# Head 3 of a four-head graph attention gets one mask above and one below zero

## The chip, the cores and the metric

The kernel runs on one core of one Trainium2 chip. The metric is device time in microseconds (us) of a whole execution. Three runs of the kernel before took 2867.06, 2867.73 and 2874.82 us (median 2867.73). The execution that the profiler recorded took 2861.78 us, of which 2860.0 us lie between its first and its last instruction.

## What is computed

Two layers over one graph of 8192 nodes with 128 features, whose adjacency matrix `adj` (8192 x 8192, of 0 and 1, about one in a thousand set) is used by both. The first is graph attention with four heads of 32 features, the second two rounds of a graph convolution. Cut to what matters:

```python
h = jnp.einsum('ni,hid->hnd', x, W)
s_dst = jnp.einsum('hnd,hd->hn', h, a_dst)
s_src = jnp.einsum('hnd,hd->hn', h, a_src)
energy = leaky_relu(s_src[:, :, None] + s_dst[:, None, :], 0.2)
attention = softmax(where(adj[None] > 0, energy, -9e15), axis=-1)
h_prime = einsum('hij,hjd->hid', attention, h)
```

Before the first layer and before the second the features are normalised and clipped at zero, and each layer's result is added to its input. The second layer is `relu(h @ w_self.T + (A @ h) @ w_neigh.T)`, twice.

## The kernel before, in words

The leaky ReLU has two slopes, so that the exponential of an energy is a product of a factor of the row and a factor of the column, with one pair of factors where the energy is above zero and another where it is below. Softmax over a row is then two masked sums: over the edges whose energy is above zero (the mask "above") and over the edges whose energy is not. The kernel holds each source node's features times its column factors in `X`, once per head for either sign: 33 columns (`HC`, 32 features and a one for the denominator) for above and 33 for below, each as a high and a low float16 part. TensorE multiplies masks by these columns.

Three stages follow one another: an input stage, the attention stage (the one that the change is in) and the graph stage. The attention stage works on 8 groups of 1024 destination nodes (8 planes of 128, index `k`), and in each group goes over 64 blocks of 128 source nodes (index `n`). A block `n` of a group passes three engines:

- ScalarE (ACT) compares, head by head, the 1024 row terms in `SN` with the block's column terms and writes a mask of one byte per pair (`compare` of `scalar`, L544). `act_heads` says how many heads ACT takes, 3 or 2 of the 4; VectorE (DVE) does the rest (`compare` of `vector`, L599).
- DVE clears in all four heads' masks what is no edge, with one bitwise "and" of 128x2048 16-bit words (`mask`, L611). The edges come out of packed bits: `unpack` (L581) makes the edges of 8 blocks (`CHUNK`) with 8 instructions of 128x512 words, two in each of four blocks. Masks lie in 4 slots (`SLOTS`), so that masks can be at most 4 blocks ahead of TensorE (`masks_free`).
- TensorE (PE) multiplies, for each plane: the plain edges by the below columns of all four heads (132 columns), high and low part, and each head's mask by its above and below columns (66 columns), high and low part (`product`, L503 and L504). The sums stay in 7 banks of PSUM for the whole group (`pieces` lays 48 places of 66 columns into them; in plane 1 the edges lie in two banks, and take four products of 66 columns).

At the group's end ACT and DVE copy the banks to `EV` (`copy_acc`, L564, L625, L627), and 11 DVE instructions (`epilogue`) turn the sums into the group's output; they stand among the next group's blocks by the table `EP_AT`. Below is had as edges minus mask, in the first of the 11.

Between blocks, PE also packs the adjacency of the next group's 8 tiles into bits (`Packing.pack`, L129: 8 products of 8 columns a unit, 8 units a tile; `PACK_AT` says at which block); GpSimd's queue loads the tiles, ACT keeps the packed words (`keep`, L136). The row terms `SN` of the next group are loaded by SyncE's queue (L453) once both engines have done the last compare of the group. PE and the others run the groups 0 to 6 in a loop and group 7 behind it (DVE: group 0 ahead, 1 to 6 in the loop, 7 behind).

Of the kernel before, what the change touches and what calls it, by code (L numbers as in the profile page):

```python
# [29 lines left out]
ALU = mybir.AluOpType  # L30
ACT = mybir.ActivationFunctionType
AX = mybir.AxisListType
F32 = mybir.dt.float32
# [28 lines left out]
CHUNK = 8  # L62
GW = PLANES * P
SLOTW = 2 * HC
SLOTS_A_BANK = 7
BANKW = SLOTS_A_BANK * SLOTW
# [4 lines left out]
PACK_AT = {7 * m + step: (m, (2 * step, 2 * step + 1)) for m in range(PLANES) for step in range(4)}  # L71
KEEP_AT = {7 * m + 7: m for m in range(PLANES)}
EP = 11
EP_AT = {3: 0, 6: 1, 10: 2, 13: 3, 14: 4, 15: 5, 16: 6, 18: 7, 22: 8, 26: 9, 30: 10}


def act_heads(n):

    return 3 if n % 5 in (1, 3) else 2


def pieces(k):

    s = 6 * k
    if s % SLOTS_A_BANK == SLOTS_A_BANK - 1:
        edges = [(None, s, 1), (None, s + 1, 1)]
    else:
        edges = [(None, s, 2)]
    return edges + [(h, s + 2 + h, 1) for h in range(HEADS)]
# [328 lines left out]
def attention_stage(nc, mem, packing, x, srow_dram, x1_dram):  # L418

    X, TB, NT, AB, MEAN, HMAX, PK = (mem[n] for n in ("X", "TB", "NT", "AB", "MEAN", "HMAX", "PK"))  # L420
    with ExitStack() as ctx:
# [3 lines left out]
        MK = sb("MK", [P, SLOTS, HEADS, GW], F8)  # L425
        SN = sb("SN", [P, HEADS, GW], F32)
        EV = sb("EV", [P, PLANES, HEADS + 2, SLOTW], F32)
        XG = sb("XG", [P, HEADS, PLANES, HD], F32)
        SM = sb("SM", [P, 2, PLANES, HEADS], F32)
        acc = [ctx.enter_context(nc.psum_tensor(f"acc{i}", [P, 512], F32)) for i in range(ACC_BANKS)]  # L430
        EVf = EV[:].rearrange("p k s x -> p (k s x)")
# [4 lines left out]
        gt_act, gt_dve = sem("gt_act"), sem("gt_dve")  # L436
        masks_ready = sem("masks_ready")
# [8 lines left out]

        def bank_width(b):
            return min(BANKW, PLANES * 6 * SLOTW - b * BANKW)

# [41 lines left out]
        @block.tensor  # L491
        def _(pe):
            def product(g, n, k, h, s, width, first):
                bank, col = s // SLOTS_A_BANK, s % SLOTS_A_BANK * SLOTW
                out = acc[bank][:, col:col + width * SLOTW]
                if h is None:
                    lhs = AU[:, n // CHUNK % 2, n % CHUNK, k, :].bitcast(F8)
                    heads = slice(0, HEADS) if width == 2 else slice(2 * (s - 6 * k), 2 * (s - 6 * k) + 2)
                    rhs = [X[:, n, part, heads, HC:2 * HC] for part in range(2)]
                else:  # L500
                    lhs = MK[:, n % SLOTS, h, k * P:(k + 1) * P]
                    rhs = [X[:, n, part, h, :] for part in range(2)]
                pe.matmul(out, lhs, rhs[0], start=first, stop=False, skip_group_check=True)  # L503
                return pe.matmul(out, lhs, rhs[1], start=False, stop=(n == NB - 1), skip_group_check=True)  # L504

            def group(g, packs):
                for n in range(NB):
                    if packs and n in PACK_AT:
                        m, units = PACK_AT[n]
                        for o in units:  # L510
                            packing.pack(pe, g * 8 + (8 + m), o)
                    pe.wait_ge(masks_ready, g * NB + (n + 1))
                    pe.sem_inc(waited, 1)
                    for k in range(PLANES):
                        for h, s, width in pieces(k):
                            bank = s // SLOTS_A_BANK
                            first = n == 0 and s % SLOTS_A_BANK == 0
                            if first:
                                if bank % 2 == 0:
                                    pe.wait_ge(ev_dve, g * 4 + (bank // 2 + 1))  # L520
                                else:
                                    pe.wait_ge(ev_act, g * 3 + (bank // 2 + 1))
                                pe.sem_inc(waited, 1)
                            mm = product(g, n, k, h, s, width, first)
                            if n == NB - 1 and (s + width) % SLOTS_A_BANK == 0:
                                mm.then_inc(acc_done, 1)
                    mm.then_inc(masks_free, 1)
# [4 lines left out]
            group(OCT - 1, False)  # L532

        @block.scalar
        def _(act):
# [17 lines left out]
            def steps(g, packs):  # L553
                for n in range(EARLY + 1, NB):
                    compare(g, n)
                    if packs and n in KEEP_AT:
                        m = KEEP_AT[n]
                        packing.keep(act, g * 8 + (8 + m), g + 1, 8 * m)

            def copy_acc(g):  # L560
                act.wait_ge(ep, g * EP + 1)
                for bank in (1, 3, 5):
                    act.wait_ge(acc_done, g * 6 + (bank + 1))
                    act.copy(EVf[:, bank * BANKW:bank * BANKW + bank_width(bank)], acc[bank][:, 0:bank_width(bank)]) \  # L564
                       .then_inc(ev_act, 1)

            act.sem_inc(ev_act, 3)
# [568 lines left out]
```

## Time and profile before

| | |
|---|---|
| median of three runs | 2867.73 us |
| the profiled execution, and its span | 2861.78 us, 2860.0 us |
| PE, DVE, ACT busy over the span | 2666.2, 2020.1, 1473.0 us |
| attention products (L503, L504), first and last | 153.4 us, 1853.0 us |
| graph stage's first load on the chain that ends last | 1872.03 us |

Busy time of matmuls is the union of their lifetimes, and each lives longer than the distance to the next: for one's price, the start of the next is to be read. On DVE and ACT as well an instruction begins a little before the one ahead of it ends. A wait's releaser "issue" stands for time in which the engine waited for nothing that the profile shows.

### The profile page before, as it was taken

How to read it: one execution, taken by the hardware profiler on the slowest of the kernel's cores; microseconds unless marked ns; L12 is line 12 of the kernel's file. 1: busy time of each engine (PE TensorE's matmuls, PEld its weight loads, DVE VectorE, ACT ScalarE, POOL GpSimd, SP SyncE). 2: the span in 40 equal slices, each digit the busy share in tenths (PEclk: the TensorE clock that was granted, in tenths of full speed). 3: DMA queues.
4: the chain of work that ended last, by engine and by line, in shares of the span. 5: the costliest groups of instructions: out<-in, count | busy, mean ns of one | idle time of the engine just before them, and what ended most of it. 6: DMA issues, size and time to landing. Idle time of an engine off the chain costs nothing. (4 is left out here: it accounts for less than half of the span.)

```text
span 2860.0 us, 117686 instructions
## 1 busy us (share of the span) xinstructions
PE 2666.2 (93%) x50825; PEld 2131.9 (75%) x50825; DVE 2020.1 (71%) x6603; ACT 1473.0 (52%) x1510; POOL 191.8 (7%) x266
## 2 busy tenths in 40 slices
PE   4589999989989999999999999979999999999999
PEld 4589999989989989989989999934444444444444
DVE  5777787788777788777777789777555556555554
ACT  3478877877877878877877888722000000000000
POOL 1111011111111101101101000000000000000000
PEclk9789999999999999999999999989999999999999
DMA  7765455455455445445545310020000000000000
GB/s 111 88 75 50 45 63 63 38 70 64 38 69 60 44 63 65 45 63 63 47 63 62 33 33 18 4 86 1 1 1 0 0 0 1 26 5 30 0 29 15
DMA packets 59501, 116.71 MB, mean 41 GB/s; under 512 B 6816, under 2 KB 16032, under 8 KB 59040
## 3 DMA queue, kind: packets, MB, share of 16 engines
q0 software_dynamic: 36864, 67.13, 27.2%
q1 hardware_dynamic: 22176, 42.54, 4.3%
q8 instruction: 399, 6.54, 0.9%
q14 instruction: 62, 0.51, 0.1%
HBM read 302.45 MB, written 8.52 MB: 109 GB/s over the span
## 5 line engine op out<-in xcount | busy, mean ns | idle before, releaser
L503 PE MATMUL acc<-X,MK 128*128 128x66 f16 x16384 | 1499.8, 194 | 31.3 <-issue 31.1
L544 ACT ACTIVATE MK<-SN,TB 128x1024 fp8e5<-128x1024 f32 x1232 | 1327.8, 1139 | 350.0 <-PE acc L504 311.3
L504 PE MATMUL acc<-X,MK 128*128 128x66 f16 x16384 | 1497.9, 193 | 2.8 <-issue 2.7
L503 PEld LDWEIGHTS acc<-X,MK 128*128 128x128 fp8e5 x16384 | 1250.3, 97 | 35.6 <-issue 35.6
L504 PEld LDWEIGHTS acc<-X,MK 128*128 128x128 fp8e5 x16384 | 1142.9, 98 | 3.9 <-issue 3.8
L503 PE MATMUL acc<-X,AU 128*128 128x132 f16 (+1 forms) x4608 | 932.2, 217 | 10.7 <-DVE MK L611 6.4
L504 PE MATMUL acc<-X,AU 128*128 128x132 f16 (+1 forms) x4608 | 931.1, 216 | 7.5 <-issue 7.3
L811 PE MATMUL sum<-ED,HS 128*128 128x512 fp8e5 x4096 | 891.6, 379 | 1.5 <-ACT HS L939 0.7
L611 DVE TENSOR_TENSOR MK<-MK,AU 128x2048 uint16<-128x2048 uint16 x512 | 626.5, 1224 | 294.5 <-ACT MK L544 286.8
L811 PEld LDWEIGHTS sum<-ED,HS 128*128 128x128 f16 x4096 | 400.9, 98 | 481.0 <-issue 6.4
L954 DVE TENSOR_SCALAR ED<-PK 128x128 uint16 (+1 forms) x4096 | 463.0, 189 | 373.2 <-PE sum L811 373.1
L599 DVE TENSOR_SCALAR MK<-SN,NT 128x1024 fp8e5<-128x1024 f32 x816 | 585.5, 748 | 66.9 <-DMA SN<-srow 53.4
L504 PEld LDWEIGHTS acc<-X,AU 128*128 128x128 fp8e5 x4608 | 431.1, 98 | 10.0 <-issue 9.7
L503 PEld LDWEIGHTS acc<-X,AU 128*128 128x128 fp8e5 x4608 | 429.1, 97 | 11.1 <-issue 10.6
L114 POOL DMA_DIRECT2D CA<-in_adj x256 | 190.7, 745 | 1415.1 <-PE PKP L129 1384.1
L129 PE MATMUL PKP<-PW,CA 128*128 128x8 bf16 x4096 | 171.4, 174 | 58.4 <-DMA CA<-in_adj 31.4
L933 ACT ACTIVATE NH<-sum,SC 128x512 f32<-128x512 f32 x16 | 10.6, 686 | 376.8 <-PE sum L811 366.5
L129 PEld LDWEIGHTS PKP<-PW,CA 128*128 128x128 fp8e5 x4096 | 157.7, 117 | 60.6 <-issue 60.2
L933 ACT ACTIVATE NH<-sum 128x512 f32<-128x512 f32 x16 | 9.1, 596 | 362.2 <-PE sum L811 351.0
L581 DVE TENSOR_SCALAR AU<-PK 128x512 uint16 (+1 forms) x504 | 121.2, 286 | 0.0
L939 ACT CAST HS<-bank 128x512 f16<-128x512 f32 x16 | 9.2, 588 | 95.4 <-PE bank L854 95.4
L136 ACT CAST PK<-PKP 128x512 f32 (+1 forms) x64 | 36.2, 565 | 36.8 <-PE PKP L129 36.8
(113 smaller groups left out, 672.4 us busy)
## 6 DMA issues: line engine op xcount, KB each, us to landing
CA<-in_adj POOLq DMA_DIRECT2D x256, 256.0 KB, 5.8
SN<-srow SPq DMA_DIRECT2D x32, 512.0 KB, 5.4
PK<-in_x SPq DMA_DIRECT2D x8, 512.0 KB, 11.6
XG<-in_x SPq DMA_DIRECT2D x8, 512.0 KB, 9.2
x<-XG SPq DMA_DIRECT2D x8, 512.0 KB, 6.6
H1T<-x SPq DMA_DIRECT2D x8, 512.0 KB, 6.5
XL<-x SPq DMA_DIRECT2D x16, 256.0 KB, 3.1
out<-XL SPq DMA_DIRECT2D x16, 256.0 KB, 3.1
```

Of the source, the lines that this page charges most:

```text
L114: pool.dma_start(self.CA[:, c, :], self.strips[T, c]).then_inc(self.strip_in[c], 16)
L129: mm = pe.matmul(self.PKP[:, o * PLANES + b, :], columns[:, b, :], self.PW[:], start=True, stop=True)
L136: act.copy(self.PK[:, ds(u, 1), :, ds(word, 8)].squeeze(1), self.PKP[:]).then_inc(self.pk_ready, 1)
L503: pe.matmul(out, lhs, rhs[0], start=first, stop=False, skip_group_check=True)
L504: return pe.matmul(out, lhs, rhs[1], start=False, stop=(n == NB - 1), skip_group_check=True)
L544: c = act.activation(MK[:, n % SLOTS, h, :], SN[:, h, :], ACT.Relu, bias=TB[:, n, h:h + 1], scale=BIG, saturate=False)
L581: dve.tensor_scalar(AU[:, q % 2, :, b, :], PK[:, ds(g, 1), CHUNK * q:CHUNK * q + CHUNK, :].squeeze(1), abs(6 - b), 0x4040, ALU.logical_shi ...
L599: c = dve.tensor_scalar(MK[:, n % SLOTS, h, :], SN[:, h, :], NT[:, n, h:h + 1], 2.0, ALU.is_gt, ALU.mult, saturate=False)
L611: dve.tensor_tensor(m, m, edges.unsqueeze(1).broadcast_to([P, HEADS, GW // 2]), ALU.bitwise_and) \
L811: mm = pe.matmul(acc[m][:], HS[:, n, part, :], edges, start=(n == 0 and part == 0), stop=(n == NB - 1 and part == 1))
L933: act.activation(NH[:, m % 2, :], acc[m][:], ACT.Copy, scale=scale).then_inc(nh_ready, 1)
L954: op = dve.tensor_scalar(ED[:, slot, :, b, :], PK[:, 2 * p:2 * p + 2, ds(n, 1), :].squeeze(2), abs(6 - b), 0x4040, ALU.logical_shift_left ...
```

## The change

Head 3 no longer gets its below sums as edges minus mask. DVE makes two masks for it, above (mask and edges) and below (above, exclusive or edges), which lies in a fifth place of the slot. PE multiplies the above mask by the above columns and the below mask by the below columns, 66 columns each as both parts (high, low) go through one product into two places; the edges are then multiplied by three heads' below columns (99 in the place of 132). The two parts of head 3 are added in a new first instruction of the epilogue.

With it go: the sums lie by planes (`home`; planes 0 to 5 a bank each, planes 6 and 7 in bank 6 with the rest in the ends of the others); `CHUNK` is 4 and an `unpack` is 128x256 words; ACT takes 3 heads in the blocks with `n % 5` of 0, 2, 4 (38 of 64 blocks; before, 1 and 3, 26 of 64); tiles are packed over six blocks in the place of four, one tile at the very head of a group, and behind it come the edge products of the group's first four blocks, ahead of any wait for masks; the last block goes through planes 6 and 7 first; PE and ACT run group 0 ahead of the loop.

```diff
-CHUNK = 8
+CHUNK = 4
+XH = HEADS - 1
+AW = XH * HC
-PACK_AT = {7 * m + step: (m, (2 * step, 2 * step + 1)) for m in range(PLANES) for step in range(4)}
+PACK_FIRST = {0: [(0, u) for u in range(8)]}
-    return 3 if n % 5 in (1, 3) else 2
+    return 3 if n % 5 in (0, 2, 4) else 2
...
-        MK = sb("MK", [P, SLOTS, HEADS, GW], F8)
+        MK = sb("MK", [P, SLOTS, HEADS + 1, GW], F8)
...
+            def edges_of(g, n, k):
+                place = home(k)[0]
+                if n == 0 and k == 0:
+                    pe.wait_ge(ev_dve, g * 5 + 5)
+                    pe.sem_inc(waited, 1)
+                edges = AU[:, n // CHUNK % 2, n % CHUNK, k, :].bitcast(F8)
+                add_to(place, n, edges, X[:, n, 0, 0:XH, HC:2 * HC], n == 0 and k < 7, False)
+                add_to(place, n, edges, X[:, n, 1, 0:XH, HC:2 * HC], False, n == NB - 1)
+            def heads_of(n, k):
+                slots, last = home(k)[1], n == NB - 1
+                for h in range(XH):
+                    mask = MK[:, n % SLOTS, h, k * P:(k + 1) * P]
+                    add_to(slots[h], n, mask, X[:, n, 0, h, :], False, False)
+                    add_to(slots[h], n, mask, X[:, n, 1, h, :], False, last)
+                add_to(slots[3], n, MK[:, n % SLOTS, XH, k * P:(k + 1) * P], X[:, n, :, XH, 0:HC], False, last)
+                return add_to(slots[4], n, MK[:, n % SLOTS, HEADS, k * P:(k + 1) * P], X[:, n, :, XH, HC:2 * HC], False, last)
             def group(g, packs):
                 for n in range(NB):
+                    for m, o in packs.get(n, ()):
+                        packing.pack(pe, g * 8 + (8 + m), o)
+                    if n == 0:
+                        pe.wait_ge(unpacked, g * (2 * NB) + PLANES)
+                        pe.sem_inc(waited, 1)
+                        for c in range(CHUNK):
+                            for k in range(PLANES):
+                                edges_of(g, c, k)
                     pe.wait_ge(masks_ready, g * NB + (n + 1))
...
-            with nc.tensor.Fori(0, OCT - 1) as g:
-                group(g, True)
+            group(0, {**PACK_AT, **PACK_LATER})
+            with nc.tensor.Fori(1, OCT - 1) as g:
+                group(g, {**PACK_AT, **PACK_FIRST})
...
-                dve.wait_ge(gt_dve, g * NB + (n + 1))
-                dve.wait_ge(gt_act, g * NB + (n + 1))
-                dve.tensor_tensor(m, m, edges.unsqueeze(1).broadcast_to([P, HEADS, GW // 2]), ALU.bitwise_and) \
-                   .then_inc(masks_ready, 1)
+                dve.wait_ge(gt_dve, g * NB + (n + 1))
+                dve.tensor_tensor(m[:, XH], m[:, XH], edges, ALU.bitwise_and).then_inc(above_ready, 1)
+                dve.wait_ge(gt_act, g * NB + (n + 1))
+                dve.tensor_tensor(m[:, 0:XH], m[:, 0:XH], edges.unsqueeze(1).broadcast_to([P, XH, GW // 2]), ALU.bitwise_and)
+                dve.wait_ge(above_ready, g * NB + (n + 1))
+                dve.tensor_tensor(m[:, HEADS], m[:, XH], edges, ALU.bitwise_xor).then_inc(masks_ready, 1)
...
+                for k in (1, 3, 5):
+                    dve.wait_ge(acc_done, g * 8 + (k + 3))
+                    dve.tensor_copy(EV[:, k, :], acc[:, k, 0:PLANEW]).then_inc(ev_dve, 1)
+                dve.tensor_copy(EV[:, 7, AW:AW + SLOTW], acc[:, 5, PLANEW:PLANEW + SLOTW]).then_inc(ev_dve, 1)
+                dve.wait_ge(ev_act, g * 5 + 10)
+                dve.tensor_copy(EV[:, 6, AW:PLANEW].rearrange("p (s x) -> p s x", x=SLOTW),
+                                acc[:, 0:5, PLANEW:PLANEW + SLOTW]).then_inc(ev_dve, 1)
...
+                    op = dve.tensor_tensor(split[:, :, 0], split[:, :, :, 0], split[:, :, :, 1], ALU.add)
```

On DVE, two blocks in a row of a group, one with two compares and one with one. Before: L599 compares, L611 clears the masks, L581 unpacks edges.

```order
L599 TENSOR_SCALAR MK<-SN,NT 128x1024 x2
L581 TENSOR_SCALAR AU<-PK 128x8x64 x2
L611 TENSOR_TENSOR MK<-MK,AU 128x2048
L599 TENSOR_SCALAR MK<-SN,NT 128x1024
L581 TENSOR_SCALAR AU<-PK 128x8x64 x2
```

Of the changed kernel, at the same place (L618 compares, L629 and L631 clear, L633 makes the below mask, L606 unpacks):

```order
L618 TENSOR_SCALAR MK<-SN,NT 128x1024 x2
L606 TENSOR_SCALAR AU<-PK 128x4x64 x4
L629 TENSOR_TENSOR MK<-MK,AU 128x512
L631 TENSOR_TENSOR MK<-MK,AU 128x1536
L633 TENSOR_TENSOR MK<-MK,AU 128x512
L618 TENSOR_SCALAR MK<-SN,NT 128x1024
L606 TENSOR_SCALAR AU<-PK 128x4x64 x4
```

One instruction of 2048 words became three of 512, 1536 and 512; the unpacks are as many words in twice as many instructions.

On PE, the head of a group in the loop. Before: packing of two units (L129), then for each plane edges (`AU`) and masks (`MK`).

```order
L530 UNCONDITIONAL_BRANCH
L530 ISA
L125 REGISTER_ALU
L129 MATMUL PKP<-PW,CA 128x8 x16
L512 ISA
L520 ISA
L503 MATMUL acc<-X,AU 128x132
L504 MATMUL acc<-X,AU 128x132
L503 MATMUL acc<-X,MK 128x66
L504 MATMUL acc<-X,MK 128x66
```

Of the changed kernel (L137 packs, L502 is every attention product):

```order
L551 UNCONDITIONAL_BRANCH
L551 ISA
L133 REGISTER_ALU
L137 MATMUL PKP<-PW,CA 128x8 x64
L530 ISA
L509 ISA
L502 MATMUL acc<-X,AU 128x99 x64
L535 ISA
L502 MATMUL acc<-X,MK 128x66 x64
```

A whole tile's packing and 64 edge products moved ahead of the first product that needs a mask; the loop's branch still stands ahead of all of them.

## Rows read from the trace of the kernel before

**Rows 1.** The page: busy times by engine, and the 40 slices of PE.

```profile
PE 2666.2 (93%) x50825; PEld 2131.9 (75%) x50825; DVE 2020.1 (71%) x6603; ACT 1473.0 (52%) x1510; POOL 191.8 (7%) x266
PE   4589999989989999999999999979999999999999
```

**Rows 2.** Busy time by stretch: PE, PEld, DVE, ACT, POOL; then PE's clock, DMA share, GB/s.

```profile
1021.00:1026.00 5.00, 4.80 (x80) 4.78 (x81) 4.76 (x6) 1.23 (x2) 0.77 (x1) 0.50 0.44 38
1022.00:1237.00 215.00, 206.16 (x5762) 204.74 (x5761) 169.80 (x246) 170.12 (x165) 25.34 (x32) 0.98 0.51 58
1666.20:1853.30 187.10, 187.04 (x5248) 186.91 (x5248) 165.19 (x236) 158.84 (x151) 0.00 (x0) 0.99 0.03 9
```

**Rows 3.** Timeline of PE: start us, duration us, instruction, in the last group.

```profile
1700.17 0.22 PE L503 MATMUL acc<-X,AU 128*128 128x132 f16 x1
1700.23 0.22 PE L504 MATMUL acc<-X,AU 128*128 128x132 f16 x1
1700.29 0.19 PE L503 MATMUL acc<-X,MK 128*128 128x66 f16 x1
1700.32 0.19 PE L504 MATMUL acc<-X,MK 128*128 128x66 f16 x1
```

**Rows 4.** Timeline of PE where groups 1, 4 and 7 begin; idle time in brackets.

```profile
369.09 0.67 PE L129 MATMUL PKP<-PW,CA 128*128 128x8 bf16 x16 [3.67 <-issue]
1015.06 0.20 PE L503 MATMUL acc<-X,MK 128*128 128x66 f16 x1 [2.10 <-issue]
1021.16 0.67 PE L129 MATMUL PKP<-PW,CA 128*128 128x8 bf16 x16 [4.10 <-issue]
1666.19 0.27 PE L503 MATMUL acc<-X,AU 128*128 128x132 f16 x1 [4.08 <-DVE EV L625]
```

**Rows 5.** Timeline of DVE over the change from group 3 to group 4.

```profile
1001.58 1.41 DVE L599 TENSOR_SCALAR MK<-SN,NT 128x1024 fp8e5<-128x1024 f32 x2
1003.02 1.23 DVE L611 TENSOR_TENSOR MK<-MK,AU 128x2048 uint16<-128x2048 uint16 x1
1004.17 0.75 DVE L599 TENSOR_SCALAR MK<-SN,NT 128x1024 fp8e5<-128x1024 f32 x1
...
1007.35 1.70 DVE L581 TENSOR_SCALAR AU<-PK 128x512 uint16 x8
1013.80 0.75 DVE L599 TENSOR_SCALAR MK<-SN,NT 128x1024 fp8e5<-128x1024 f32 x1 [4.75 <-DMA SN<-srow]
1016.09 0.75 DVE L599 TENSOR_SCALAR MK<-SN,NT 128x1024 fp8e5<-128x1024 f32 x1 [1.54 <-DMA SN<-srow]
...
1018.74 1.72 DVE L625 COPY EV<-acc 128x462 f32<-128x462 f32 x3
1020.38 0.56 DVE L627 COPY EV<-acc 128x396 f32<-128x396 f32 x1
```

**Rows 6.** DVE groups by form: mean ns of one tell what size costs.

```profile
L661 DVE TENSOR_TENSOR EV<-EV,AB 128x2112 f32<-128x2112 f32 x8 | 18.8, 2352 | 0.1
L657 DVE TENSOR_TENSOR EV<-EV 128x1056 f32<-128x1056 f32 x8 | 10.0, 1251 | 0.2 <-DVE EV L627 0.2
```

**Rows 7.** Timeline of DVE in the graph stage: eight unpacks of 128 words.

```profile
2010.76 0.91 DVE L954 TENSOR_SCALAR ED<-PK 128x128 uint16 x8
```

**Rows 8.** Timeline of ACT over the same change of groups.

```profile
1002.87 3.23 ACT L544 ACTIVATE MK<-SN,TB 128x1024 fp8e5<-128x1024 f32 x3 [0.46 <-PE acc L504]
1009.97 1.15 ACT L544 ACTIVATE MK<-SN,TB 128x1024 fp8e5<-128x1024 f32 x1 [3.87 <-DMA SN<-srow]
...
1015.49 1.49 ACT L564 COPY EV<-acc 128x462 f32<-128x462 f32 x3
```

**Rows 9.** Waits: engine and line, for whom, us in total, times, longest.

```profile
ACT MK L544 <- PE acc L504: 311.3, 377, 5.4
DVE MK L611 <- ACT MK L544: 286.8, 192, 2.6
...
PE acc L503 <- DVE MK L611: 6.4, 1, 6.4
```

More of the change, by code:

```diff
@@ L424, in attention_stage @@
         AU = sb("AU", [P, 2, CHUNK, PLANES, QW], U16)
[L425 removed]
+        MK = sb("MK", [P, SLOTS, HEADS + 1, GW], F8)
         SN = sb("SN", [P, HEADS, GW], F32)
[L427 removed]
+        EV = sb("EV", [P, PLANES, PLANEW], F32)
         XG = sb("XG", [P, HEADS, PLANES, HD], F32)
         SM = sb("SM", [P, 2, PLANES, HEADS], F32)
[L430 to L431 removed]
+        acc = ctx.enter_context(nc.psum_tensor("acc", [P, ACC_BANKS, 512], F32))
         waited = sem("waited")
@@ L436, in attention_stage @@
         gt_act, gt_dve = sem("gt_act"), sem("gt_dve")
+        above_ready = sem("above_ready")
         masks_ready = sem("masks_ready")
@@ L492, in _, with add_to @@
         def _(pe):
[L493 to L504, printed above, removed]
+            def add_to(place, n, lhs, rhs, first, last):
+                bank, col = place
+                width = rhs.free_size()
+                return pe.matmul(acc[:, bank, col:col + width], lhs, rhs, start=first, stop=last, skip_group_check=True)
@@ L512, in group @@
                     pe.wait_ge(masks_ready, g * NB + (n + 1))
                     pe.sem_inc(waited, 1)
[L514 to L526, printed above, removed]
@@ L527, in group @@
-                    mm.then_inc(masks_free, 1)
+                    for k in (6, 7, 0, 1, 2, 3, 4, 5) if n == NB - 1 else range(PLANES):
+                        if n >= CHUNK:
+                            edges_of(g, n, k)
+                        mm = heads_of(n, k)
+                        if n == NB - 1:
+                            mm.then_inc(acc_done, 1)
+                    if n < NB - 1:
+                        mm.then_inc(masks_free, 1)
+                    else:
+                        pe.wait_ge(acc_done, g * 8 + 8)
+                        pe.sem_inc(masks_free, 1)
@@ L584, in unpack @@
                                   ALU.bitwise_and).then_inc(unpacked, 1)
-            def unpack_first(g):
-                dve.wait_ge(packing.pk_ready, g * 8 + 9)
-                for b in range(PLANES):
-                    unpack(g, 0, b)
             def compare(g, n):
@@ L634, in step @@
                         compare(g, n + 1)
-                if n % CHUNK >= 4:
-                    if n // CHUNK + 1 < NB // CHUNK:
-                        for b in range(2):
-                            unpack(g, n // CHUNK + 1, 2 * (n % CHUNK - 4) + b)
-                    elif n == NB - 1 and not last:
-                        unpack_first(g + 1)
+                if n % CHUNK >= 2:
+                    q = n // CHUNK + 1
+                    to, q = (g, q) if q < NB // CHUNK else (g + 1, 0)
+                    if q == 0 and last:
+                        return
+                    if q > 0:
+                        for b in range(4):
+                            unpack(to, q, 4 * (n % CHUNK - 2) + b)
+                    elif n == NB - 1:
+                        dve.wait_ge(packing.pk_ready, to * 8 + 9)
+                        for b in range(PLANES):
+                            unpack(to, 0, b)
             def epilogue(g, i):
```

104 lines of the change are left out of this document (51 added, 53 removed).

## The prediction

> **What bounds the kernel now.** I read the page first, then busy time by stretch, then the timelines of single engines at a group's change. The page shows PE busy nearly everywhere between the input stage and the end, DVE and ACT much less [rows 1]. The change touches the attention stage alone, so I look at that: in a looped group (the row 1022 to 1237) PE is busy 206.16 of 215.00 us, DVE 169.80 and ACT 170.12 [rows 2]. Who waits for whom says the same: ACT waits 311.3 us for PE's products to free a slot, DVE 286.8 us for ACT's masks [rows 9], PE once 6.4 us for masks, at the stage's start. So PE bounds the stage, but with only a fifth of the time left to DVE. In group 7, which has no packing, the distance is smaller: 187.04 against 165.19 of 187.10 us [rows 2]. Six groups, from the head of group 1 to that of group 7, last (1666.19 - 369.09) / 6 = 216.2 us each [rows 4]; group 0 lasts 215.7 (from the first product at 153.4 us, the table above).
>
> A group's change has its own structure. PE idles 2.10 us within its last block and 4.10 us ahead of the next group's packing, both put down to "issue", that is to nothing in the data [rows 4], and then runs its first 5 us at half clock (0.50, 1.2 GHz) [rows 2]. DVE meanwhile waits 4.75 + 1.54 us for the next row terms [rows 5].
>
> **PE.** In the timeline, a product of 132 columns is followed by the next after 60 ns, one of 66 after 30 ns [rows 3]. A block before is 14 x 60 + 68 x 30 ns = 2.88 us. No product of 99 columns stands in this trace; between the two it costs at least 30 and at most 60 ns. I take the middle, 45 ns, since price follows columns in those two rows. Then a block loses 16 x 15 ns = 0.24 us and a group 15.4 us (bounds 0 and 30.7). Head 3's two products of 66 columns take the place of two of 66: nothing. The packing is 512 products a group as before, at 33 ns ((0.67 - 0.17) / 15 us [rows 4]); it is moved, not made less. PE alone would make a looped group 216.2 - 15.4 = 200.8 us.
>
> **DVE.** Fixed price and price per word first. Between 1056 and 2112 elements of 32 bits an operation of two tensors grows from 1251 to 2352 ns [rows 6]: 1.04 ns each and 150 ns fixed. The mask of 2048 words lives 1.23 us, which leaves 0.525 ns per 16-bit word, and the next instruction begins 1.15 us after it [rows 5], 0.08 earlier than its end. So one of 512 words holds the engine 0.07 + 0.27 = 0.34 us and one of 1536 words 0.88.
>
> - Masks: 0.34 + 0.88 + 0.34 = 1.56 in place of 1.15 us, +0.41 a block, +26.2 us a group. The exclusive or stands nowhere in this trace; from below it costs 0.20 (what an unpack of as many words costs), from above 0.60 (the 32-bit price). I take the "and"'s price, an operation of two tensors of the same words.
> - Unpacks: eight of 512 words in 1.70 us, the last living 0.29: 0.20 each [rows 5]; eight of 128 words in 0.91: 0.10 each [rows 7]. One of 256 then costs 0.136, and 128 x 0.136 - 64 x 0.20 = +4.5 us.
> - Compares: 102 become 90 (ACT takes 166 in place of 154), at 0.66 us (1.41 - 0.75, [rows 5]): -7.9 us.
> - Epilogue: the new add of 528 elements 0.62, the subtraction by a quarter shorter -0.28: +0.3 us. The copies move about as many elements as before: 0.
>
> Sum: 169.8 + 26.2 + 4.5 - 7.9 + 0.3 = 192.9 us busy. To this come waits. A mask that needs the compare just ahead of it begins 0.78 us after that compare's start (1002.24 to 1003.02) and not 0.66 [rows 5], so 0.12 is lost, in 28 blocks of a group (no unpack or epilogue between): 3.4 us. And the row terms at the change: 6.3 us, or less, if ACT is so far ahead that the first loads leave earlier, some 3.5. DVE alone thus makes a group of 200 to 203 us.
>
> The Trainium skill's page "VectorE: DVE Perf Modes" (section "The DRAIN you can't avoid") reports that a semaphore behind each of eight copies cost nothing extra. By that the 3.4 us would be zero and DVE's group 196 to 199 us; the row with 0.78 against 0.66 speaks otherwise, and I go by the row.
>
> **ACT.** 12 more compares at (3.23 - 1.15) / 2 = 1.04 us and two more copies of some 0.45 (three in 1.49 [rows 8]): 170.1 + 12.5 + 0.9 = 183.5 us, and 3.87 us of waiting for row terms. That stays under 190: no bound, but ACT can no longer run ahead much.
>
> **The group's head.** Packing a tile (64 x 33 ns = 2.1 us) and 64 edge products (2.9 us) now stand ahead of the first wait for masks. But they stand behind the loop's branch, and the 4.10 us are ahead of the packing already now. The edge products also wait for all copies of the sums; DVE's end at 1020.94 [rows 5], and PE resumed at 1021.16. So I expect the head no earlier than before: 0. Should the idle time go in full, with half of the slow 5 us, it is -8.7 us.
>
> The Trainium skill's page "Runtime: NRT & Kernel Launch" (section "Instruction fetch mechanics") says that a taken branch breaks the sequential prefetch, so that the target has to be fetched before the engine goes on. That rule speaks against this part of the change: the idle time at the head would stay, whatever is put behind the branch. The "issue" rows agree with it as far as they go.
>
> **Sum.** Looped group: PE 200.8, DVE 200 to 203; two engines this close do not meet without loss, I take 202. Groups 1 to 6: 6 x 14.2 = -85 us. Group 0 has no epilogue on DVE, so it goes by PE: -15 us. Group 7 turns over: PE 187 - 15.4 = 172 us, DVE 165.2 + 23.6 + 3.4 = 192 us, so DVE ends it, 5 us later than now. The last epilogue, behind which nothing runs, adds 0.5 us. Together -95 us on the profiled execution's 2861.8 (span 2860.0): 2767 us. The median of runs lies 5.9 us above that execution, so 2772 us. Input and graph stage stay.
>
> **Rivals.**
>
> 1. *The head closes.* Packing and edge products fill the change, the clock stays at its full level, and PE's floor falls to about 192; DVE then sets the group by its work, 197 us with loads early. 6 x 5 us less: 2742 us. For it: the slow stretch and 6.2 us of idle are there to be won. Against: "issue" idle has no data behind it, and DVE has no room.
> 2. *DVE is the bound by its own waits.* The exclusive or waits for a semaphore that DVE itself raises two instructions earlier; if this empties the engine each time (0.12 us as above), 64 x 0.12 = 7.7 us a group: DVE some 209.5 us. 6 x 7.5 + 7.7 = 53 us more: 2825 us. For it: a wait on DVE's own work shows that price. Against: the long "and" lies between.
> 3. *Slower.* The exclusive or goes at the 32-bit price (0.60) and drains as well (0.12): +0.38 us a block, 24.6 a group. DVE's group is 226 us; 6 x 24 + 16 in group 0 + 25 in group 7 = 185 us more: 2957 us. It decides from about 0.21 us a block above my masks' price, where groups 0 to 6 give back what they win. For it: the operation is unmeasured, and DVE has nothing left. Against: the "and" goes at half the 32-bit price.
> 4. *Nothing moves*: the price lies just at that point, 2868 us.
>
> **How the numbers follow.** Forecast 0.52 (own range 2752 to 2792), head closed 0.15, own waits 0.25, slower 0.05, nothing 0.03. Less than 0.3%, some 8.6 us, can't be told from no change here. Faster: 0.92, same 0.03, slower 0.05. The range holds the forecast, most of the first two rivals and no more than two tenths outside: 2738 to 2830 us. The bounds for 99 columns matter on the good side little, since DVE then bounds; at 60 ns they would end in the last rival.
>
> **What would show it.** Right: products of 99 columns 45 ns apart; the three mask instructions 0.34, 0.88 and 0.34 us apart; DVE busy near 193 us in a looped group with its waits for ACT mostly gone; PE with small waits for masks among the blocks and again about 4 us of "issue" ahead of the packing; group 7 longer than 187 us. Wrong: a mask step above 1.8 us, a head without idle time, or ACT named as what DVE waits for over tens of us.

## The result and the profile after

The changed kernel takes 2852.1 us (median of 20 runs, 2843.0 to 2870.8) where the kernel before takes 2867.2 us (20 runs beside them): a ratio of 0.9959, 95% interval 0.9942 to 0.9976. It is faster, by 15 us at the medians and by 12 us by the ratio, which takes in all runs. The forecast was 95 us, and the time lies above the predicted range.

The profiled execution of the changed kernel took 2864.6 us (span 2862.8). That is 12.5 us above its median, while the execution of before lay 5.4 us below its own. So the two traces stand 3 us apart the other way round, and a difference of some us between them has to be held against the medians.

From the page after: busy times, the instruction queue, and the costliest lines (line, shapes and count, then busy us and mean ns, then idle before them with its main releaser).

```profile
PE 2599.8 (91%) x49801; PEld 2060.8 (72%) x49801; DVE 2206.0 (77%) x8059; ACT 1564.1 (55%) x1622; POOL 153.6 (5%) x266
...
q8 instruction: 388, 6.36, 0.9%
...
L565 ACT ACTIVATE MK<-SN,TB 128x1024 fp8e5<-128x1024 f32 x1328 | 1415.3, 1138 | 259.2 <-PE acc L502 213.6
L502 PE MATMUL acc<-X,MK 128*128 128x66 f16 x32768 | 1416.9, 195 | 80.9 <-issue 69.3
...
L502 PE MATMUL acc<-X,AU 128*128 128x99 f16 x8192 | 1018.2, 213 | 46.3 <-DVE MK L633 13.1
```

PE's busy time fell by 66 us against [rows 1], DVE's rose by 186. Busy time by stretch after, a looped group and the last one, answers to [rows 2]:

```profile
1244.00:1458.00 214.00, 195.55 (x5649) 193.66 (x5646) 192.88 (x427) 181.87 (x179) 20.41 (x32) 0.98 0.53 59
1670.00:1853.00 183.00, 172.04 (x4972) 169.76 (x4968) 179.11 (x395) 165.05 (x156) 0.00 (x0) 1.00 0.03 9
```

DVE is busy 192.88 us in a looped group and ACT 181.87, close to what was forecast. But neither these nor PE's 195.55 fill the 214 us. What PE waited for between 160 and 1850 us tells why. First the kernel before (engine, line, for whom, us in total, times, longest), then the changed one:

```profile
PE acc L503 <- issue: 31.1, 31, 3.5
PE PKP L129 <- issue: 26.8, 10, 4.5
PE acc L504 <- issue: 10.1, 19, 1.1
```

```profile
PE acc L502 <- issue: 80.1, 65, 2.6
PE PKP L137 <- issue: 40.3, 19, 4.7
PE acc L502 <- DVE MK L633: 13.8, 22, 1.3
PE acc L502 <- DVE EV L649: 9.6, 2, 6.7
```

Idle time put down to "issue", to nothing in the data, grew from 68 to 120 us. That is 52 us, most of what PE's shorter work gave. Part of it may belong to this one execution, which lies above its median; but the kernel without the exclusive or (below), whose profiled execution lies at its median, has 113 us as well.

What "issue" is here can be read from the trace's DMA packets. Queue 8 carries packets of 16,384 bytes, which the page calls "instruction" (388 after, 399 before), one for every 126 products or so with their weight loads. In the kernel before, 59 of the 61 idle stretches of PE above 0.2 us (between 160 and 1850 us) end 1.2 to 1.8 us after such a packet has landed; after the change it is 81 of the 83 that are put down to "issue". A packet lands every 4.5 us or so, so by chance about one in seven would end there. An example is the head of group 2 in the changed kernel: PE's timeline (start us, duration us, instruction, idle before), and behind it the packets of queue 8 in the same stretch.

```profile
568.86 0.33 PE L137 MATMUL PKP<-PW,CA 128*128 128x8 bf16 x6 [4.44 <-issue]
572.17 2.12 PE L137 MATMUL PKP<-PW,CA 128*128 128x8 bf16 x58 [2.98 <-issue]
574.16 4.25 PE L502 MATMUL acc<-X,AU 128*128 128x99 f16 x64
580.10 3.08 PE L502 MATMUL acc<-X,MK 128*128 128x66 f16 x94 [1.70 <-issue]
```

```
packet starts   lands     PE goes on
565.74          567.10    568.86
569.22          570.74    572.17
577.74          578.70    580.10
```

Packing stops after 6 of 64 products, with all its data there. It goes on 1.43 us after the next packet. Such gaps also stand in the middle of groups. In block 19 of group 2 (PE after, then DVE at the same place) the products stop within a plane, although the masks of that block had been ready for 3.4 us:

```profile
638.56 0.26 PE L502 MATMUL acc<-X,AU 128*128 128x99 f16 x2
638.65 0.32 PE L502 MATMUL acc<-X,MK 128*128 128x66 f16 x5
640.87 0.25 PE L502 MATMUL acc<-X,MK 128*128 128x66 f16 x3 [1.90 <-issue]
```

```profile
634.82 0.42 DVE L633 TENSOR_TENSOR MK<-MK,AU 128x512 uint16<-128x512 uint16 x1
```

The packet landed at 639.44 us, PE resumed at 640.87. The Trainium skill's page "Runtime: NRT & Kernel Launch" (section "Instruction fetch mechanics") says that an engine's instructions come in blocks of 16 KiB by a DMA queue of the engine's own, and that crossing a block's end is mostly hidden. Size and queue agree with these packets. By count it is mostly hidden here too, as 81 of 362 packets in the stage end a gap; but those gaps are nearly all of the 120 us.

The prices on DVE can be read from its timeline after, in two blocks of group 5:

```profile
1302.18 1.41 DVE L618 TENSOR_SCALAR MK<-SN,NT 128x1024 fp8e5<-128x1024 f32 x2
1303.62 0.43 DVE L629 TENSOR_TENSOR MK<-MK,AU 128x512 uint16<-128x512 uint16 x1
1303.97 0.95 DVE L631 TENSOR_TENSOR MK<-MK,AU 128x1536 uint16<-128x1536 uint16 x1
1304.83 0.42 DVE L633 TENSOR_TENSOR MK<-MK,AU 128x512 uint16<-128x512 uint16 x1
1305.17 0.75 DVE L618 TENSOR_SCALAR MK<-SN,NT 128x1024 fp8e5<-128x1024 f32 x1
1305.95 0.43 DVE L629 TENSOR_TENSOR MK<-MK,AU 128x512 uint16<-128x512 uint16 x1
```

From start to start, the "and" of 512 words holds the engine 0.35 us, the one of 1536 words 0.86, the exclusive or 0.34. The mask behind a compare that it needs begins 0.78 us after that one's start, as in [rows 5].

### The profile page after: what moved, and what is told of

Same layout as the page of the kernel before. It is cut to its first block and busy times, and to the rows that moved or that the text cites. A ratio compares the mean times of both kernels' runs of the same rounds, so it can differ in the third digit from the quotient of the medians.

```text
span 2862.8 us, 116735 instructions
## 1 busy us (share of the span) xinstructions
PE 2599.8 (91%) x49801; PEld 2060.8 (72%) x49801; DVE 2206.0 (77%) x8059; ACT 1564.1 (55%) x1622; POOL 153.6 (5%) x266
## 5 line engine op out<-in xcount | busy, mean ns | idle before, releaser
L565 ACT ACTIVATE MK<-SN,TB 128x1024 fp8e5<-128x1024 f32 x1328 | 1415.3, 1138 | 259.2 <-PE acc L502 213.6
L502 PE MATMUL acc<-X,MK 128*128 128x66 f16 x32768 | 1416.9, 195 | 80.9 <-issue 69.3
L502 PEld LDWEIGHTS acc<-X,MK 128*128 128x128 fp8e5 x32768 | 1343.6, 98 | 94.9 <-issue 94.0
L502 PE MATMUL acc<-X,AU 128*128 128x99 f16 x8192 | 1018.2, 213 | 46.3 <-DVE MK L633 13.1
L618 DVE TENSOR_SCALAR MK<-SN,NT 128x1024 fp8e5<-128x1024 f32 x720 | 521.2, 748 | 88.0 <-DMA SN<-srow 55.1
L502 PEld LDWEIGHTS acc<-X,AU 128*128 128x128 fp8e5 x8192 | 528.5, 99 | 44.5 <-issue 43.7
L631 DVE TENSOR_TENSOR MK<-MK,AU 128x1536 uint16<-128x1536 uint16 x512 | 487.9, 953 | 75.7 <-ACT MK L565 74.6
L122 POOL DMA_DIRECT2D CA<-in_adj x256 | 152.5, 597 | 1473.7 <-PE PKP L137 1443.8
L629 DVE TENSOR_TENSOR MK<-MK,AU 128x512 uint16<-128x512 uint16 x512 | 216.4, 423 | 17.8 <-issue 5.7
L137 PE MATMUL PKP<-PW,CA 128*128 128x8 bf16 x4096 | 181.9, 174 | 52.9 <-issue 40.5
L633 DVE TENSOR_TENSOR MK<-MK,AU 128x512 uint16<-128x512 uint16 x512 | 214.4, 419 | 0.0
L137 PEld LDWEIGHTS PKP<-PW,CA 128*128 128x128 fp8e5 x4096 | 163.9, 117 | 55.9 <-issue 55.2
L606 DVE TENSOR_SCALAR AU<-PK 128x256 uint16 (+1 forms) x1016 | 159.0, 222 | 0.0
L940 ACT ACTIVATE HB<-ZB 128x512 f32<-128x512 f32 x16 | 10.1, 629 | 35.8 <-DVE ZB L1022 35.8
```

The costliest lines, as they stand in the source:

```text
L122: pool.dma_start(self.CA[:, c, :], self.strips[T, c]).then_inc(self.strip_in[c], 16)
L137: mm = pe.matmul(self.PKP[:, o * PLANES + b, :], columns[:, b, :], self.PW[:], start=True, stop=True)
L502: return pe.matmul(acc[:, bank, col:col + width], lhs, rhs, start=first, stop=last, skip_group_check=True)
L565: c = act.activation(MK[:, n % SLOTS, h, :], SN[:, h, :], ACT.Relu, bias=TB[:, n, h:h + 1], scale=BIG, saturate=False)
L606: dve.tensor_scalar(AU[:, q % 2, :, b, :], PK[:, ds(g, 1), CHUNK * q:CHUNK * q + CHUNK, :].squeeze(1), abs(6 - b), 0x4040, ALU.logical_shi ...
L618: c = dve.tensor_scalar(MK[:, n % SLOTS, h, :], SN[:, h, :], NT[:, n, h:h + 1], 2.0, ALU.is_gt, ALU.mult, saturate=False)
```

## The experiments

Three theories were tested. *Late instructions*: the gain goes into blocks of instructions that arrive late, because of the loop's branch and because of the strip loads (`CA<-in_adj`, 256 KB each) that run beside them. *DVE bound*: the new DVE work sets the pace. *Dearer products*: PE's new work costs more than was forecast. Ratios are to the kernel before, timed beside each kernel, with their 95% intervals; the median of before was 2862 to 2867 us in the four series. "Issue", "masks" and "copies" are PE's waits as the view above gives them, between 160 and 1850 us.

### The loop of PE written out

```diff
-            with nc.tensor.Fori(1, OCT - 1) as g:
+            for g in range(1, OCT - 1):
```

The changed kernel:

> The changed kernel with TensorE's groups 1 to 6 written out one behind the other, without the loop and its branch; every other engine as it was. Theory (late instructions): TensorE's idle time put down to issue is time in which its next block of instructions has not landed, and a branch makes it start over. Then the 2 to 4 us of issue idle in blocks 61 and 62 and the 4.2 to 4.9 and 2.6 to 3.2 us at the head go, some 6 us a group after what the copies and masks still hold: 30 to 36 us less than the changed kernel, about 2818. Rival (masks and copies set the pace): the same time is waited for data, 2852.

The kernel before, with the same edit:

> The kernel before with TensorE's groups written out without the loop and its branch. Late instructions: the 2.10 us in the last block go, of the 4.10 us at the head the copies still hold some 2: 3 to 4 us in six groups, 18 to 25 us less, about 2845. Rival (masks and copies set the pace): 2867.

Measured: 2835.5 us after (0.9908, 0.9876 to 0.9941) and 2850.6 before (0.9945, 0.9927 to 0.9963). The branch costs both kernels alike, 16 to 17 us, so it explains nothing of the missing gain, which stays at 15 us. Less came of it than was expected (2818 and 2845 us). Issue falls to 79 us after and to 42 before. The long gaps at the heads go, and PE waits there for copies (16.5 us after, 22.7 before); the gaps amid the groups stay.

### No strip loads

```diff
-        if o % 2 == 0:
+        if o % 2 == 0 and not loaded:
             pe.wait_ge(self.strip_in[o // 2], T * 16 + 16)
...
-            for T in range(PLANES, N // P):
-                packing.load_tile(pool, T)
```

> The changed kernel without GpSimd's loads of adjacency strips in the attention stage; TensorE packs the strips it has again and again, so the later groups' edges are those of an earlier tile. Late instructions: the blocks of instructions no longer queue behind these loads, the issue idle among the blocks (some 8 to 12 us in groups 1 to 6) goes, that at the branch stays: 2790 to 2800. Rival (masks set the pace): the changed kernel's 2852.

> The kernel before without GpSimd's strip loads in the attention stage (later groups' edges are those of an earlier tile). Late instructions: of its 69 us of issue idle some 40 are ahead of the loop's branch and behind it and stay, the rest goes: about 2835 to 2845; so the loads cost the kernel before some 25 to 30 us and the changed one 76, and without them the change gains 60 to 70. Rival (the loads cost both the same, the change's loss lies elsewhere): 2790, the change gains 15 as with loads.

Measured: 2776.3 us (0.9692, 0.9662 to 0.9722) after and 2814.3 (0.9806, 0.9766 to 0.9846) before. The loads cost the changed kernel 76 us and the kernel before 53; without them the change gains 38 us. Both expectations missed: after, more came than the 52 to 62 us of the theory, and before, the time lies between the theory (2835 to 2845) and its rival (2790). PE's waits, first after, then before, both without loads:

```profile
PE PKP L137 <- issue: 33.8, 11, 4.5
PE acc L497 <- DVE MK L628: 33.3, 54, 1.3
...
PE acc L497 <- DVE EV L644: 10.2, 2, 6.5
```

```profile
PE PKP L129 <- issue: 25.7, 6, 4.7
...
PE acc L498 <- issue: 16.2, 7, 2.9
```

What is left of issue stands at the loop's branch; amid the groups it has gone. A looped group of the changed kernel, by stretch:

```profile
557.30:762.50 205.20, 194.16 (x5638) 193.43 (x5636) 191.64 (x428) 181.69 (x179) 0.00 (x0) 0.98 0.06 19
```

The edit also takes away the wait for a strip ahead of every second unit of packing. But two thirds of the issue idle with the loads stood at attention products (80.1 us at L502), which wait for no strip, so it is the loads that delay them. Now masks are what PE waits for next: 33 us.

### Both edits together

> The changed kernel without strip loads and without TensorE's loop. If loads and branch are all that makes instructions late: no issue idle of more than some us is left in the whole stage, and the time falls by the 32 us that the branch still cost, less what the copies hold at the head: 2745 to 2760. Rival (a rate of instructions TensorE cannot exceed at all): issue idle stays at 30 us or more, 2776.

> The kernel before without strip loads and without the loop: no issue idle, copies hold the head; 2790 to 2800, so that the change alone, with instructions on time on both sides, gains 40 to 50 us. If it gained the 95 us of the prediction: 2845.

Measured: 2766.4 us (0.9661, 0.963 to 0.9692) and 2802.0 (0.9778, 0.9749 to 0.9806). Of PE's idle time in the changed kernel this is left:

```profile
PE acc L497 <- DVE MK L628: 33.3, 53, 1.3
PE acc L497 <- DVE EV L644: 26.0, 7, 5.7
...
PE acc L497 <- issue: 3.8, 3, 1.3
PE PKP L137 <- issue: 2.4, 3, 1.5
```

Loads and branch together are nearly the whole of the issue idle: 6 us of 120 remain. Of the 28 us that the branch gives back here, PE waits 16 for the copies of the sums (26.0 us against 10.2), so the time falls by 10 us, and both kernels stay above what was expected. The change gains 36 us under these conditions, where 40 to 50 were expected.

### Only PE's shorter work, in the kernel before

```diff
-                    heads = slice(0, HEADS) if width == 2 else slice(2 * (s - 6 * k), 2 * (s - 6 * k) + 2)
+                    from_head = 0 if width == 2 else 2 * (s - 6 * k)
+                    heads = slice(from_head, min(from_head + 2 * width, HEADS if n == 0 else HEADS - 1))
+                    out = out[:, 0:(heads.stop - heads.start) * HC]
```

> The kernel before, with edge products of 99 columns in place of 132 from block 1 on (head 3's plain edge sum is left out there); masks, compares and unpacks as before. Only TensorE gets less work, 16 x 15 ns a block, some 120 us in all. Late instructions: the shorter blocks meet more late instruction blocks, a part of the gain is lost: 2780 to 2810. Rival (VectorE took the gain): with VectorE's load as before the gain arrives whole, 2745 to 2755.

Measured: 2812.2 us (0.9811, 0.9779 to 0.9843), at the upper end of what the theory expected. DVE has its old work here and PE's waits for masks are 0.6 us in all, yet only 55 us arrive of about 100 that PE's work became shorter (0.19 us a block, 512 blocks). Issue takes the rest:

```profile
PE acc L505 <- issue: 48.2, 36, 3.8
PE acc L506 <- issue: 39.9, 42, 2.4
PE PKP L129 <- issue: 24.5, 8, 4.4
```

That is 113 us in place of 68. So it takes neither the new masks nor the new head for the gain to be lost: a PE that runs through a block of instructions sooner waits longer for the next.

### The old head

In the changed kernel, the first tile's packing goes back to blocks 3 to 6 and the edge products to their blocks.

```diff
-                        for c in range(CHUNK):
-                            for k in range(PLANES):
-                                edges_of(g, c, k)
...
-                group(g, {**PACK_AT, **PACK_FIRST})
+                group(g, {**PACK_AT, **PACK_LATER})
```

> The changed kernel with the head of a group as before: the first tile's packing in blocks 3 to 6 of every group, each block's edge products in the block; all else as changed. If the new head is what makes instructions late behind the branch (two more gaps of 1.9 and 2.2 us in groups 2 to 6 than before): 15 to 25 us less than the changed kernel, 2827 to 2837. Rival (the branch and the loads do it, whatever stands behind): 2845 to 2860.

Measured: 2854.9 us (0.9952, 0.9931 to 0.9973), the changed kernel's own time within the intervals. Issue is 104 us, masks and copies 18 each. So the new order at the head, taken as a whole, neither wins nor costs; the theory that it is what makes instructions late is not borne out, and its rival is.

### No exclusive or

```diff
-                return add_to(slots[4], n, MK[:, n % SLOTS, HEADS, k * P:(k + 1) * P], X[:, n, :, XH, HC:2 * HC], False, last)
+                return add_to(slots[4], n, MK[:, n % SLOTS, XH, k * P:(k + 1) * P], X[:, n, :, XH, HC:2 * HC], False, last)
...
-                dve.wait_ge(above_ready, g * NB + (n + 1))
-                dve.tensor_tensor(m[:, HEADS], m[:, XH], edges, ALU.bitwise_xor).then_inc(masks_ready, 1)
```

With the loads:

> The changed kernel without the exclusive or; TensorE multiplies the above mask in its place, so head 3's below sums are left out. VectorE has 0.34 us a block less. Late instructions: only groups 0 and 7, where TensorE waits for masks (14 us each), gain: 15 to 25 us less, 2827 to 2837. Rival (VectorE bounds every group): 0.34 x 64 x 8 = 174 us at most, at least 70 less, under 2780.

Without them:

> The changed kernel without strip loads and without the exclusive or (TensorE uses the above mask in its place). With instructions on time VectorE's 0.34 us a block can be seen: TensorE's waits for masks (some 5 us in each of groups 1 to 6, 6 in group 0, 14 in group 7) go: 2735 to 2750. If VectorE sets the pace far more widely: under 2700. If it does not at all: 2776.

Measured: 2843.3 us (0.9927, 0.9902 to 0.9951) with loads, 9 us less than the changed kernel. Without loads 2730.2 (0.9539, 0.9504 to 0.9573), 46 us less than the same kernel with the operation. PE's waits for masks fall from 33.3 to 1.5 us there, and a group lasts some 200 us:

```profile
PE acc L497 <- DVE MK L626: 1.5, 4, 0.6
```

So DVE is a bound behind the first one. With the loads in place it costs 9 us, less than the 15 to 25 expected, because PE is late by itself; when instructions are on time it costs 46, a little more than expected. With the loads, most of it lies in the last group, in which nothing is loaded for packing: by the traces that group falls from 186.0 to 173.6 us, the looped ones by 1.9 us each (these two executions lie 22 us apart, the medians 9).

### Smaller loads, spread over the blocks

The loop is written out, and each strip is loaded as two halves of 64 partitions. Each half waits for one more block of the group.

```diff
+                    for half in range(2):
+                        if T > PLANES:
+                            pool.wait_ge(masks_free, (T - 1 - PLANES) * PLANES + 2 * c + half + SLOTS)
+                            pool.sem_inc(packing.loads_waited, 1)
+                        rows = slice(64 * half, 64 * half + 64)
+                        pool.dma_start(packing.CA[rows, c, :], packing.strips[T, c][rows]).then_inc(packing.strip_in[c], 16)
```

> The changed kernel without TensorE's loop, and each strip load cut into two halves of 64 partitions that are issued one block apart, so that eight loads of 128 KB a tile spread evenly over eight blocks instead of bursts of 256 KB. Late instructions: what a block of instructions queues behind is shorter, issue idle falls from 86 to 30 to 50 us: 2795 to 2815. Rival (the amount of loads, not their bursts, delays instructions): as without the loop, 2835.

Measured: 2819.9 us (0.9833, 0.9797 to 0.9869). Issue falls to 38 us, but copies rise to 38 (16.5 in the written-out kernel): the last tile's halves now run in the blocks in which the next row terms are loaded, and these land after 8.3 us in place of 5.5. So the next kernel loads the last tile earlier, one strip a block:

```diff
-                            pool.wait_ge(masks_free, (T - 1 - PLANES) * PLANES + 2 * c + half + SLOTS)
+                            at = c if T % PLANES == 0 else 2 * c + half
+                            pool.wait_ge(masks_free, (T - 1 - PLANES) * PLANES + at + SLOTS)
```

> The changed kernel, written out and paced, except that a group's last tile hands its loads out earlier (one strip a block, blocks 56 to 59), so that none runs beside the next group's row terms. In the paced kernel the row terms landed after 8.3 us in place of 5.5 and the copies, then TensorE, came 5 to 6 us later in each group. If these loads did that: 15 to 30 us less than the paced kernel, 2790 to 2805. Rival (halves as such slow the row terms): 2820.

And the same pacing in the kernel before:

> The kernel before with TensorE's groups written out and its strip loads cut in halves and paced in the same way, one half a block. Against its form without the loop alone (2851): late instructions: issue idle falls from 47 to some 20 us, 2825 to 2835; and the change, which then gains more than the 15 us that it gains as it stands, ends 20 to 35 us below it when paced too. Rival (pacing helps both alike): 2835, 15 us apart.

Measured: 2790.0 us (0.9748, 0.9708 to 0.9787) for the changed kernel, faster than both kernels, and 2825.7 (0.9875, 0.9838 to 0.9912) for the kernel before. Row terms land after 5.5 us again. PE's waits of the first, and one of its looped groups by stretch:

```profile
PE acc L512 <- issue: 29.6, 46, 2.2
PE acc L512 <- DVE MK L643: 25.3, 40, 1.3
...
PE acc L512 <- DVE EV L659: 15.8, 6, 5.7
PE PKP L138 <- issue: 4.7, 6, 1.6
```

```profile
560.00:766.00 206.00, 196.58 (x5642) 194.31 (x5640) 192.29 (x428) 181.62 (x180) 39.91 (x64) 0.98 0.63 60
```

As many bytes move as in the changed kernel (60 GB/s against 59), and issue is 34 us. So it isn't the number of bytes that delays the instructions. The edit changes the size of a load and the time at which it is issued together, and which of the two matters was not told apart.

### What a product of 66 columns costs

A block without packing takes 2.72 us after, where 2.64 was forecast. Products of 99 columns are 45 ns apart as forecast, so those of 66 average 31.2 ns in place of 30. Two candidates were tried, both without loads. One lets head 3's products read 66 columns in one run rather than two runs of 33:

```diff
-                add_to(slots[3], n, MK[:, n % SLOTS, XH, k * P:(k + 1) * P], X[:, n, :, XH, 0:HC], False, last)
+                add_to(slots[3], n, MK[:, n % SLOTS, XH, k * P:(k + 1) * P], X[:, n, 0, XH, :], False, last)
```

> The changed kernel without strip loads, and head 3's two products read 66 columns that lie side by side (its sums are then other ones) in place of two runs of 33. If the two runs make these products dearer (ten products of a plane took 339.9 ns on average, 334.2 in the kernel before with 99 columns): a block of 2.72 us becomes 2.67, some 15 to 20 us less, 2756 to 2762. If not: 2776 and 2.72 us a block.

Measured: 2775.3 us (0.9694, 0.9659 to 0.9728), the time of the kernel without loads, and blocks of 2.71 us. It isn't the two runs, or by less than 1 ns in ten products. The other lets every product begin at an even place of PSUM, by a column of padding:

```diff
-AW = XH * HC
+AW = XH * HC + 1
```

> The changed kernel without strip loads, with one column of padding behind each plane's 99 edge sums, so that every product's place in PSUM begins at an even column, as in the kernel before (now the heads' places begin at 99 and beyond, odd). If odd places make the products of 66 columns dearer (31.2 ns on average in place of 30): a block of 2.72 us becomes 2.66 to 2.68; the time falls by up to 20 us, to 2755 to 2770, as VectorE waits in part. If not: 2776 and 2.72 us.

Measured: 2769.0 us (0.9667, 0.9638 to 0.9695). Ten products of a plane take 336 ns in place of 340, where 330 was forecast, and a block 2.69 us. The kernel without padding shows the same within itself: plane 7, whose masks' sums lie mostly at even places, takes 336 ns there, and planes 0 to 6 take 339 to 342. With the same padding the paced kernel gets no faster:

> The changed kernel written out, loads paced and the last tile's handed out earlier, with the padding column. If even places make the products cheaper: 2770 to 2785; if not 2790.

Measured: 2793.7 us (0.9745, 0.9717 to 0.9774) beside 2790.0. In its trace the ten products take 336 ns as well (340 in the paced kernel); but issue is 50 us in place of 34, as much as the shorter products should give (8 x 4 ns in 512 blocks, 16 us).

The kernel before with 99 columns, above, says something on the rest. Its ten products take 334 ns, at even places and in the old order, so some 4 of the 10 ns come with the narrower edge products alone.

### The medians side by side

| | before | changed | gain |
|---|---|---|---|
| loop, whole strips | 2867.2 | 2852.1 | 15 |
| written out, whole strips | 2850.6 | 2835.5 | 15 |
| written out, paced halves | 2825.7 | 2790.0 | 36 |
| loop, no loads | 2814.3 | 2776.3 | 38 |
| written out, no loads | 2802.0 | 2766.4 | 36 |

Where instructions arrive on time, or nearly, the change is worth 36 to 38 us. Late instructions take 21 to 23 of these. From the scatter of the runs, each gain is known to within 5 to 8 us (an estimate).

## Why the prediction missed

The direction and the prices on DVE and ACT held; the sum did not. In the trace of each kernel a looped group lasts (mean of groups 1 to 6, in us, by the first mask product of each; gaps over 0.25 us sorted by what came just before they ended):

| step | forecast | measured |
|---|---|---|
| group before | 216.2 | 216.1 |
| PE's work | -15.4 | -10.2 (0.16 x 64) |
| issue | 0 | +9.8 (9.6 to 19.4) |
| masks and copies | +1.2 | +1.0 |
| group after | 202 | 217.3 (the steps make 216.7) |

The execution after lies 12.5 us above its median and the one of before 5.4 us below. If that lies in the six looped groups, 3 us each, a group gains 2 us at the medians.

1. **The step that failed first is "PE alone would make a looped group 216.2 - 15.4".** It subtracts work from a period that already holds idle time and lets that idle time stand. The base of 216.2 us had 9.6 us of "issue" in it, and the prediction looked at it only at the group's head. It grew to 19.4 as PE's work shrank. The runs without loads show its first cause, the written-out loop its second: without loads the group is 210.7 us before and 204.3 after. Even so the change gains 36 to 38 us with instructions on time and not 95; the rest is in the steps below. The 2776 us of that kernel lies near the predicted 2772, but that is no confirmation: the forecast reached it from a base which has the delay in it.

2. **The term "14 x 60 + 68 x 30 ns" was mis-sized after the change.** The 99 columns at 45 ns were right, the middle between two rows. The 66 columns were taken at 30 ns as in [rows 3] and cost 31.2 on average in the new order, so a block loses 0.16 us in place of 0.24. That is 5.2 us a group, some 36 us over groups 0 to 6. Odd places in PSUM are some 4 of the 10 ns a plane, and 4 came with 99 columns in the kernel before already; why is open.

3. **DVE's prices were right.** "And" and exclusive or at 0.34 and 0.88 us, measured 0.34 to 0.35 and 0.86; 192.9 us busy a looped group, measured 192.88. ACT: 183.5 forecast, 181.87 measured. Two engines this close do meet with loss, as assumed, but the 1.2 us allowed for it were too few: without loads PE waits 3.9 us a looped group for masks. DVE's waits for ACT fell from 286.8 us [rows 9] to 74.6, so they are mostly gone, as expected, and still the tens of us that were named as a sign of being wrong. With neither loads nor loop 20.1 us are left, so most of them come with PE's lateness, and ACT is no bound.

4. **Group 0 "goes by PE: -15 us" was wrong.** From its first mask product to that of group 1 it fell from 216.4 to 211.4 us. The blocks got shorter by 10.2 us as elsewhere, but the packing of group 1's first tile, put at that group's head, now falls into this stretch (64 x 33 ns = 2.1 us), and PE waits 2.9 us for copies and 1.0 us for masks. (It waits 10.1 us for the stage's first masks, 6.4 before; that lies ahead of the stretch, and the first mask product starts at 154.06 us, before at 153.60.)

5. **Group 7 "turns over" was right, its size not.** PE waits 10.2 us for masks in it, and 1.5 without the exclusive or, so DVE does end it. But it lasts 186.0 us rather than 192 (186.7 before), and "group 7 longer than 187 us" did not come. DVE has less to do in it than was counted: between PE's first and last mask product it makes the masks of 61 blocks, before of 63, so it entered the group two blocks further ahead, at some 3 us a block.

6. **The head.** "I expect the head no earlier than before: 0" was right in that the head did not close, and with the old head the time is the same. But its idle time did not stay as it was: into group 2 PE idles 4.44, 2.98, 1.70 and, 6 us later, 2.03 us, 11.2 in all, where the kernel before idles 2.20 and 4.15. Groups 3 to 6 are alike, so some 4 of the 9.8 us in the table stand at the heads (an estimate). Without loads both kernels idle alike there (6.4 us after, 6.5 before), so the loads make the difference. The reason given, the loop's branch, is shown by writing the loop out, which ends the gaps of 4 us ahead of the packing. The rule quoted from the Trainium skill's page "Runtime: NRT & Kernel Launch" (section "Instruction fetch mechanics") agrees with this. The reason ought to have been carried further: if instructions can be late behind a branch, other gaps named "issue" may be late instructions too.

Of the rivals, the closing head didn't come. The exclusive or's own wait did not either: it begins 0.86 us after the start of the "and" ahead of it, no later than that one's price, so a wait on an operation with a long one between costs nothing here. The wait on the operation just ahead does: 0.78 us against 0.66, where the semaphore rule quoted from the Trainium skill's page "VectorE: DVE Perf Modes" (section "The DRAIN you can't avoid") would have no difference. The slow rival fell with the price of 0.34 us. "Nothing moves" was nearest to what was measured, for another reason than the one it gave.

What stays open: why products cost more after the edge products of 99 columns, what exactly of a load delays an instruction packet, and whether fewer and larger products would help, which wasn't tried.

## What to carry to other kernels

Before taking work off an engine that issues many short instructions, set its "issue" idle beside the landings of its instruction packets: if gaps end just behind a landing, the engine is partly paced by its instructions, and shorter work will wait for the next block. Here 45 of 100 us of shorter products and 21 to 23 us of this change's gain went that way. Spreading the bulk loads evenly in smaller pieces, away from the loads that a group's change waits for, and writing out the loop gave 62 us on top of the change's 15 (2852 to 2790 us).

## What the hardware showed that was not expected

- Packets of instructions take no longer beside the loads: a median of 0.96 us in the changed kernel, and 1.05 without loads. Those that ended a gap took 0.95 us and had begun a median of 1.05 us before PE stopped, too late to be there in time. What held back their start was not found.
- PE goes on 1.2 to 1.8 us after the landing of a late packet, with the loads and without.
- The same bytes in loads of 128 KB, one a block, left 34 us of issue, where loads of 256 KB left 79 (both with the loop written out).
- Products that begin at an odd place of PSUM cost slightly more: 340 ns for the ten of a plane where eight do, and 336 where all or most begin at even places.
